# Constant rows by transfers, a set-up in parts, the maxima's parts on POOL, the probabilities on ACT, and a new order of steps

**Trace summary.** How to read it: one execution, slowest core, us unless ns; L and a number is a source line. 1 busy time by engine, 2 the same in 40 slices (tenths; PEclk the granted TensorE clock), 3 DMA queues, 4 the chain that set the end, 5 groups by cost and what they waited for, 6 DMA issues and landing times.

```text
span 449.4 us, 7711 instructions
## 1 busy us (share of the span) xinstructions
PE 334.0 (74%) x2896; PEld 198.6 (44%) x2896; DVE 335.0 (75%) x467; ACT 224.3 (50%) x385; POOL 201.9 (45%) x189
## 2 busy tenths in 40 slices
PE   0044175988888999799889988988997997765470
PEld 0034062453455555456445645554554545334250
DVE  7844347736659999999999999899899748534860
ACT  1020224658827955685578377736745872540000
POOL 8110100014405825762666276537733862773470
PEclk9999659899969999999999999999999998985585
DMA  2210203003211330332033113301230120012001
GB/s 63 89 51 0 64 7 71 1 2 85 79 26 32 87 72 3 71 107 58 1 92 120 27 25 80 84 1 45 74 74 1 33 67 21 15 37 66 15 32 47
DMA packets 13516, 21.66 MB, mean 48 GB/s; under 512 B 5254, under 2 KB 5288, under 8 KB 13480
## 3 DMA queue, kind: packets, MB, share of 16 engines
q1 hardware_dynamic: 13480, 21.17, 17.9%
HBM read 4.38 MB, written 4.19 MB: 19 GB/s over the span
## 4 chain that ended last, share of the span: by engine, by line
PE 47%; DVE 22%; SPq 8%; issue 7%; ACT 5%; DMA 4%; POOL 4%; POOLq 0%; PEldq 0%; DVEq 0%
PE narrow L896 22%; PE wide L896 14%; SPq L351 8%; PE small L896 6%; PE sums L899 4%; DVE stack L647 2%; DMA out_dram<-y_out 2%; DMA stack<-high 2%; DVE kmax L768 2%; DVE gated L851 2%; DVE nqmax L749 2%; DVE stack L649 2%; POOL xhat L481 1%; POOL low L486 1%; PE wide L899 1%
## 5 line engine op out<-in xcount | busy, mean ns | idle before, releaser
L466 POOL TENSOR_TENSOR paired<-gated 128x512 f32<-128x512 f32 x64 | 81.3, 1282 | 69.7 <-PE sums L899 59.6
L851 DVE TENSOR_TENSOR gated<-wide,gates 128x1024 f32<-128x1024 f32 x64 | 75.6, 1217 | 16.2 <-PE wide L896 11.0
L896 PE MATMUL wide<-w_stack,stack 128*128 128x256 f16 (+1 forms) x512 | 61.2, 262 | 14.7 <-DMA stack<-high 6.8
L447 POOL TENSOR_TENSOR xhat<-centered,rstd 128x992 f32<-128x992 f32 x8 | 15.0, 1872 | 124.8 <-PE small L896 90.4
L896 PEld LDWEIGHTS wide<-w_stack,stack 128*128 128x128 f16 x512 | 41.2, 104 | 47.3 <-issue 27.0
L545 ACT ACTIVATE ek<-narrow,wscale 128x512 f32<-128x512 f32 x64 | 40.6, 685 | 21.7 <-PE small L896 11.6
L749 DVE TENSOR_REDUCE nqmax<-wide 128x32 f32<-128x1024 f32 x32 | 38.9, 1219 | 15.4 <-PE wide L896 15.3
L899 PE MATMUL sums<-ident,paired 128*128 128x128 f32 x256 | 42.2, 297 | 10.4 <-POOL paired L466 6.8
L764 DVE TENSOR_TENSOR eq<-eq,wide 128x1024 f32<-128x1024 f32 x32 | 39.0, 1218 | 13.2 <-PE wide L896 13.2
L556 ACT ACTIVATE eq<-narrow,wscale 128x512 f32<-128x512 f32 x64 | 41.1, 681 | 9.7 <-PE narrow L896 9.0
L899 PEld LDWEIGHTS sums<-ident,paired 128*128 128x128 f32 x256 | 31.0, 151 | 25.8 <-POOL paired L466 12.3
(11 more groups left out here) (147 smaller groups left out, 601.7 us busy)
## 6 DMA issues: line engine op xcount, KB each, us to landing
stack<-high SPq DMA_DIRECT2D x128, 64.0 KB, 2.0
x_in<-in_x_dram SPq DMA_DIRECT2D x8, 512.0 KB
stack<-low SPq DMA_DIRECT2D x64, 64.0 KB, 2.0
out_dram<-y_out SPq DMA_DIRECT2D x8, 512.0 KB
w_rows<-in_L_ffn_expert_w_dram SPq DMA_DIRECT2D x3, 32.0 KB
g_col<-in_L_conv_g_ln_dram SPq DMA_DIRECT2D x4, 0.1 KB
w_nat<-in_L_conv_w_qkv_dram SPq DMA_DIRECT2D x1, 48.0 KB
w_rows<-in_L_ffn_router_w_dram SPq DMA_DIRECT2D x3, 1.0 KB
```

Of the source, the lines that this page charges most:

```text
L447: nc.gpsimd.tensor_tensor(xhat[:, b % 2, :, 1:C], centered1[:].rearrange("p (g c) -> p g c", c=C)[:, :, 1:C], rstd1[:].unsqueeze(2).broadc ...
L466: nc.gpsimd.tensor_tensor(paired[:, n % PAIREDS, :, :, :], gated[:, n % GATEDS, 0:E // 2, :, :], gated[:, n % GATEDS, E // 2:E, :, :], ALU ...
L851: nc.vector.tensor_tensor(gated[:, n % GATEDS, :, :, :].rearrange("p e t c -> p t e c"), src.rearrange("p (t e c) -> p t e c", t=4, e=E), ...
L896: return nc.tensor.matmul(dst, lhs, rhs, start=start, stop=stop)
```

**Old kernel.**

| what | value |
|---|---|
| median of three runs | 448.45 us (447.31 to 449.0) |
| the profiled execution: its own time, its span | 451.15 us, 449.4 us |
| PE, DVE, ACT, POOL busy | 334.0, 335.0, 224.3, 201.9 us |
| PE in the 40 slices of the span, tenths | 0044175988888999799889988988997997765470 |
| DVE in the 40 slices | 7844347736659999999999999899899748534860 |

**Task.**

```python
q, k, v = split(W_qkv @ norm(x) + b_qkv)             # 4 heads of 32
q = softmax(q, over the 32 of a head) * 32 ** -0.5
k = softmax(k, over the 4096 positions)
out = (k @ v.T / 4096).T @ q                          # per head
x = x + norm(W_out @ out + b_out) * g
t = norm(x)
p, i = top2(softmax(t @ router_w + router_b)); p = p / sum(p)
y = x + sum of p[n] * (t @ expert_w[i[n]] + expert_b[i[n]])
```

**Patch.**

- DVE sets one tile `ones16` of 32 rows by 1024 to 1, and five transfers on SP's queue copy it, four times side by side, into the rows 96 to 127 of the five stacks. The one for `stack1` slot 0 stands between the loads of batches 1 and 2, the others behind the load of batch 3. PE waits for all five at the end of its set-up.
- `bout_rep` and the four pieces of `g_col` are loaded from ACT's queue. The set-up waits for three weights first (`loaded_first`) and for the rest later.
- The set-up is cut: on DVE `set_up_operands` right after `vsum1` of batch 0 and `set_up_scales` right after `low1` of batch 0, with the four steps on `bout_mean` and `bout_centered` moved into the second. On PE the transposes follow `xt` of batch 0, and the rest follows `xc` of batch 0, ahead of `xt` of batch 2. All of it uses the accumulator `sums` in place of `wide`.
- The two parts of the query maxima (16 pairs of instructions in all) and of the key maxima (8 pairs) are made on POOL. DVE keeps the reductions (`kred` is the last of the key's).
- In place of DVE's four steps at the end of `route`, ACT takes a logarithm, an exponential and a scaling after its exponential, and POOL makes `g2`. New waits: DVE's `query_max` and `one1` and ACT's probabilities wait for the readers of what they overwrite, and POOL's `gates` for the experts of the batch before.
- The layouts with a step of two elements become dense. All steps of `AT` are new. In one round of the new order DVE does `kmax` and `qmax` of a batch together, before `low1` of the next batch; on POOL the query's parts stand behind `xhat3` of the batch before, half by half (`xhat3` 0, `qparts` 0, `low3` 0, `xhat3` 1, `qparts` 1), and `kparts` behind one pair addition; on PE `attend`, `var2`, `cent3`, `var3` of a batch stand among `kmax` and `qmax` of the next.

```diff
-PERIOD, STEPS = 2817, range(86931)
+PERIOD, STEPS = 2113, range(45496)
...
-    "kparts": (41629,),
-    "qmax_dve": (39234, 39351, 39471, 41608),
-    "low1": (38757,),
...
+    "kred": (22872,),
+    "qmax_dve": (22233, 22233, 22440, 22532),
+    "low1": (20576,),
...
+    "qparts": (24647, 25216),
+    "kparts": (26022,),
...
-SETUP = {'pe': 22774, 'dve': 36226, 'act': 36195}
+SETUP = {'transposes': 10766, 'maxima': 13490, 'operands': 19378, 'scales': 20577, 'act': 20541}
...
-        nqmax = sb("nqmax", [P, 2, 16 * HEADS, 2])
+        nqmax = sb("nqmax", [P, 2, 16 * HEADS])
...
+            def fill_ones(stack):
+                sp.dma_start(stack[96:P, :].rearrange("c (j i) -> c j i", j=J),
+                             ones16[96:P, :].unsqueeze(1).broadcast_to([P - 96, J, N // J])).then_inc(ones_copied, 16)
...
-            for b in range(1, XINS):
+            load(1)
+            sp.wait_ge(ones_made, 1)
+            fill_ones(stack1[:, 0, :])
+            for b in range(2, XINS):
                 load(b)
+            for k in range(1, STACKS):
+                fill_ones(stack1[:, k, :])
+            for k in range(2):
+                fill_ones(stack3[:, k, :])
...
+            def query_max_parts(b, half):
+                c = query_steps
+                pool.wait_ge(wide_free, wide_turn["qmax", b, 2 * half + 1] + 1)
+                if b > 0:
+                    pool.wait_ge(narrow_full, narrow_turn["qrows", b - 1, half] + 1)
+                c.inc(nc.gpsimd.tensor_copy(qmax_nat[:, half, 0, :], nqmax[:, half, :]))
+                c.wait()
+                nc.gpsimd.tensor_tensor(qmax_nat[:, half, 1, :], nqmax[:, half, :], qmax_nat[:, half, 0, :],
+                                        ALU.subtract).then_inc(qmax_nat_ready, 1)
...
                 pool.wait_ge(probs_ready, b + 1)
+                pool.wait_ge(picked, b + 1)
+                c.inc(nc.gpsimd.tensor_tensor(g2[:], g1[:], e2[:], ALU.mult))
...
+            nc.scalar.dma_start(bout_rep[:, :], b_out.partition_broadcast(P)).then_inc(loaded, 16)
...
+                c.inc(nc.scalar.activation(e2[:], gap[:], ACT.Exp, scale=wscale[:, 2:3]))
+                c.wait()
+                c.inc(nc.scalar.activation(den[:], e2[:], ACT.Ln, bias=1.0))
+                c.wait()
+                c.inc(nc.scalar.activation(den[:], den[:], ACT.Exp, scale=-1.0))
+                c.wait()
+                nc.scalar.activation(g1[:], den[:], ACT.Copy, scale=wscale[:, 1:2]).then_inc(probs_ready, 1)
...
-                for k in range(STACKS):
-                    nc.vector.memset(stack1[96:P, k, :], 1.0).then_inc(stacks_made, 1)
-                for k in range(2):
-                    nc.vector.memset(stack3[96:P, k, :], 1.0).then_inc(stacks_made, 1)
+                nc.vector.memset(ones16[96:P, :], 1.0).then_inc(ones_made, 1)
...
-                elif part == 12:
-                    dve.wait_ge(e2_ready, b + 1)
-                    c.inc(nc.vector.tensor_scalar(den[:], e2[:], 1.0, None, ALU.add))
-                    c.wait()
-                    c.inc(nc.vector.reciprocal(g1[:], den[:]))
-                    c.wait()
-                    c.inc(nc.vector.tensor_scalar(g1[:], g1[:], wscale[:, 1:2], None, ALU.mult))
-                    c.wait()
-                    nc.vector.tensor_tensor(g2[:], g1[:], e2[:], ALU.mult).then_inc(probs_ready, 1)
```

More of the change, by code:

```diff
@@ new lines @@
+    "qexp": (15513, 15537, 15645, 15669, 15669, 15692, 15871, 16376),
+    "xt": (10747, 10765),
+    "z": (16389, 17067),
+    "qrows": (15446, 15605),
+    "attend": (17137, 17200),
+    "var2": (17166, 17204),
+    "cent3": (17240, 17341),
+    "var3": (17299, 17449),
+    "kexp": (16023, 16024, 16272, 16272, 16389, 16507, 16757, 17043),
+    "bc": (16717, 16737, 17120, 17123),
+    "experts": (19362, 19418, 19554, 19872, 20114, 20114, 20508, 20509),
+    "kmax": (15065, 15087, 15512, 15602),
@@ new lines @@
+    "qmax": (15114, 15114, 15276, 15339),
+    "xc": (13489,),
+    "router": (18507,),
+    "krow": (15773,),
+    "sums": (16679, 16712, 16712, 16788, 17061, 17062, 17065, 17065),
+    "mix": (17101,),
+    "out": (19826, 19914, 20293, 20438, 20514, 20661, 21387, 21389),
+    "root1_act": (17139,),
+    "high3": (22060, 22577),
+    "high1": (18500,),
+    "e2": (23701,),
+    "logit_act": (23471,),
+    "qexp_act": (20541, 20542, 21216, 21217, 21217, 21217, 21217, 21236),
+    "xt_act": (15212, 15213),
@@ new lines @@
+    "square1": (15963,),
+    "z_act": (21296, 21478),
+    "qrows_act": (20018, 21187),
+    "attend_act": (21610, 21739),
+    "var2_act": (21693, 21755),
+    "cent3_act": (21776, 21827),
+    "var3_act": (21813, 22068),
+    "kexp_act": (21219, 21219, 21234, 21234, 21404, 21459, 21462, 21477),
+    "vsum1": (19377,),
+    "context": (23770,),
+    "mixed": (23936,),
+    "kadd": (23161,),
+    "y": (27422, 28436),
+    "bc_dve": (23726, 23885, 24010, 24051),
+    "experts_dve": (26611, 26614, 26672, 27267, 27418, 27419, 27633, 27633),
@@ new lines @@
+    "kmax_dve": (21981, 22183, 22688, 22688),
+    "kred": (22872,),
+    "qmax_dve": (22233, 22233, 22440, 22532),
+    "low1": (20576,),
+    "route": (25761, 25761, 25765, 25765, 25838, 25838, 25841, 25841, 25964, 26049, 26077, 26133),
+    "qparts": (24647, 25216),
+    "kparts": (26022,),
+    "gates": (28655,),
+    "pairs": (28857, 29971, 30301, 30306, 30357, 30357, 30357, 30704),
+    "low3": (27230, 27594),
+    "xhat3": (26759, 27264),
+    "x2": (26597, 26699),
+    "scale1": (22005,),
@@ L489, in _ @@
             for step in STEPS:
+                for b, half in due("qparts", step):
+                    query_max_parts(b, half)
+                for b, _ in due("kparts", step):
+                    key_max_parts(b)
                 for b, _ in due("gates", step):
@@ L505, in _ @@
         def _(act):
+            nc.scalar.dma_start(bout_rep[:, :], b_out.partition_broadcast(P)).then_inc(loaded, 16)
+            for j in range(J):
+                nc.scalar.dma_start(g_col[C * j:C * j + C, :], g_ln.unsqueeze(1),
+                                    allow_slow_non_contiguous=True).then_inc(loaded, 16)
             nc.scalar.preload_act_table_set("natural_log_exp_and_others")
@@ L616, in _ @@
                 for b, _ in due("e2", step):
-                    second_exp(b)
+                    probabilities(b)
                 for b, _ in due("logit_act", step):
@@ L865, in _ @@
             for step in STEPS:
[L866 to L867 removed]
+                if step == SETUP["operands"]:
+                    set_up_operands()
+                if step == SETUP["scales"]:
+                    set_up_scales()
                 for b, _ in due("vsum1", step):
@@ L883, in _ @@
                     key_max(b, u)
-                for b, _ in due("kparts", step):
-                    key_max_parts(b)
+                for b, _ in due("kred", step):
+                    key_max_all(b)
                 for b, u in due("qmax_dve", step):
@@ L1093, in _ @@
             for step in STEPS:
-                if step == SETUP["pe"]:
-                    set_up()
+                if step == SETUP["transposes"]:
+                    set_up_transposes()
+                if step == SETUP["maxima"]:
+                    set_up_maxima()
                 for b, u in due("qexp", step):
```

151 lines of the change are left out of this document (80 added, 71 removed).

**Forecast.** DVE was taken to set the pace (95% of a 42.2 us round), PE close behind. Gains of 23 (start), 1.5, 9.5, 2 and 4 (drain) sum to 40 off the 449.4 span; forecast 409 us, own range 402 to 416, overall 394 to 429.

**After the run.** Change in run time: -9.7%.

The changed kernel takes 404.82 us (median of four runs, 404.4 to 406.5), the kernel before 448.73 beside it: a ratio of 0.9034, 95% interval 0.9 to 0.9067. The prediction said 409 (402 to 416). The profiled execution's span is 404.6 us, 44.8 shorter than before; its own time is 406.5.

What follows compares the result with a forecast made beforehand.

Steps and rivals of the forecast that it cites:

- The start: Up to batch 0's last key reduction: shorter fills and a cut set-up move it from 72.6 to 49.5 us, gaining 23.
- it has landed by about 8.0: Start: first load of x, 524 kB at 92 GB/s, lands by 8.0 us; PE starts there, not at 22.92.
- I take the lower end: Start: the five constant-row copies fit beside the loads at 1.0 us each and cost nothing; upper end 9 us later.
- The rounds: Steady rounds: PE fills 96% of a round, 39.8 us in place of 42.2, a gain of 2.4 each.
- 3.69: Rounds: us per batch that DVE loses by the moved casts, subtractions and probability steps, falling from 40.15 to 36.5.
- PE's work is unchanged at 38.16: Rounds: PE stays busy 38.16 us a round, so a round cannot fall under 38.2.
- the shorter steps add a little: 4: Drain: three experts' gatings (3 x 1.22) already lie ahead of the last key reduction; with shorter steps, 4 us gained.
- Start only: Rival, chance 0.20: POOL holds DVE's remaining small steps, rounds stay at 42.2 us; median 421 to 424.
- Transfers hold the start: Rival, chance 0.13: copies run behind the loads until 36 us, so the start gains 14, not 23; median 418.
- The floor: Rival, chance 0.12: PE never waits and rounds fall to 38.2 us; median 397.
- Slower: Rival, chance 0.09: PE waits at qrows for POOL's late query parts, 7.2 us a round; 459, deciding from 5.7 a round.
- No effect: Rival, chance 0.03: the new order costs 5.7 us a round by smaller waits, eating the start's gain; time stays.

Runs made afterwards that it cites:

- Run 11: Changed kernel with each of the first four loads of x cut into four transfers of 32 rows: 400.21 us, ratio 0.8866.
- Run 12: Changed kernel with first loads in four, and on PE batch 0's transposes before xt of batch 1, xt of batch 2 before the set-up's last wait: 391.58 us, 0.8723.
- run 2: Changed kernel with its new division of work, but in the old order of steps: 425.08 us, ratio 0.949.
- run 3: Only the new start, with old work in the old order of steps: 433.54 us, ratio 0.9661.
- run 1: Changed kernel with the maxima's parts and probabilities back on DVE in old layouts, new order kept: 422.98 us, ratio 0.9436.
- Run 8: Changed kernel without six steps of route on VectorE that break ties between equal logits: 403.73 us, ratio 0.896.
- run 7: Changed kernel with only the four steps of the probabilities back on VectorE: 409.26 us, ratio 0.9118.
- run 5: Changed kernel with only the maxima's parts back on VectorE, layout with a step of two: 419.97 us, ratio 0.9309.
- run 6: Changed kernel with the maxima's parts back on VectorE, in the dense layout: 419.66 us, ratio 0.9349.
- run 9: Changed kernel with one more POOL addition of 512 columns ahead of each half of the query's parts: 418.46 us, ratio 0.9286.

**Why the prediction was right, and where it was not.**

**The start: the mechanism held, the size was 6 us off.** Three steps failed. The first is "it has landed by about 8.0": I took the queue's rate from 2 to 8 us, 92 GB/s, for that of the load alone, but the queue also moved the weights, and from 1 to 10.3 us it made 76 GB/s in the old start and 75 in the new one. `x` came at 10.33, 2.3 us late. The second is that the second load was not priced at all: at 22.45 it cost PE 3.85 us more. It is issued at 10.06, behind the small weights, and takes another 12.4 us. The third is "I take the lower end" for the copies. They were to hide beside the loads at 1.0 us each; the last one landed 21.7 us after its issue, at 39.3, and PE stood 1.97 us for it behind `w_stack`.

These add up to 8.1 us, and the key logits came 7.9 us late (42.88 for 35), since the spacing between was near the forecast: fill 30.20 (24.1), `w_stack` 37.36 (32.0), then the wait and `xt` of batch 2. From there to the last key reduction it took 12.9 us and not 14.5. Run 11 gives back 7.5 us by the ratios (0.9034 - 0.8866, of some 449): cutting the loads also brings the copies' landing ahead of `w_stack`, so the 2 us of the third step are in it. Run 12's order of `xt` and `xc` gives 6.4 more.

**The rounds: 38.97 us for 39.8, for a partly wrong reason.** Two terms were mis-sized. First, VectorE fell by 5.7 us a round and not by 3.69. I took means over all eight batches, while in the round itself the removed steps were longer (the key's subtraction 1.19 us for a mean of 0.46, the scaling of `g1` 1.08 for 0.56). Two steps that stayed became short as well, `gap` and `mixb` (1.27 us each in the old round, 0.19 now), and one became long: `tie2`, which starts beside a scaling of POOL and goes on through part of the addition behind it.

```profile
181.68 1.86 POOL L479 TENSOR_TENSOR xhat<-centered,rstd 128x992 f32<-128x992 f32 x1 [5.78 <-PE small L934]
181.87 1.95 DVE L873 TENSOR_TENSOR tie<-logit,top 128x256 f32<-128x256 f32 x1
```

Second, "PE's work is unchanged at 38.16" made a floor that is none: the same work is busy for 36.45 us now. The new order did it. A piece of `bc` is four matmuls of 32 rows, two on each of two of PE's four groups of 32 rows; the next piece uses the other two groups. In the old order pieces stand apart, and two matmuls start together. In the new `AT` two pieces follow each other directly, and four matmuls start within 0.02 us. A piece before, and two pieces after:

```profile
199.48 1.13 PE L896 MATMUL wide<-zrec,headrows 32*128 32x512 f32 x4
...
178.15 1.14 PE L934 MATMUL wide<-zrec,headrows 32*128 32x512 f32 x8
```

Eight take as long as four, so `bc` is busy for 2.3 us of a round and not 4.5 (19.0 and 37.0 over the kernel). It is the order alone: 4.5 in runs 2 and 3, which have the old one, and 2.3 in run 1. In the old order with the new work (run 2) the rounds were 39.75, as forecast; that the new order went below is a gain that the prediction did not contain.

The reason itself, that VectorE's length set the pace, holds only in part. Run 8 took 2.2 us more off it and the round did not move; run 7 put 0.85 us back and it grew by 0.3. The parts of the maxima cost far more (runs 5 and 6: 2.2 to 2.5 us a round for some 2.7 us of VectorE's time). One reason can be their place, between the reductions and whatever VectorE does next. The old kernel's chain of waits had it, and I did not read it there:

```profile
223.55 1.23 DVE nqmax L749
...
224.80 0.21 DVE qmax_nat L756
...
225.03 1.29 DVE qmax_nat L758
226.33 2.27 DVE kmax L768 x2
```

On POOL the parts are off the chain. But a plainer reason fits the same runs: that the longer of VectorE and PE sets the round. In the changed kernel and in runs 7 and 8 VectorE is busy for 34.5, 35.3 and 32.3 us of a round, less than PE's 36.3 to 36.5; in runs 5 and 6, with the parts back, it is 37.4, more than PE. Whether 2.7 us more on VectorE, put elsewhere in the round, would cost as much as the parts do was not tried, so place and length are not told apart.

**The drain: the failed step is "the shorter steps add a little: 4".** It was 14.5. Runs 1 to 3 give 12 of them to the order alone. In the new order a batch is through sooner after its maxima: from batch 4's last key reduction to its second residual it took 351.71 - 228.63 = 123.1 us before and 307.38 - 207.00 = 100.4 after. I counted instructions ahead of the last reduction and did not read the depth of the pipe, which the steps of `AT` show.

**The rivals.** *Start only* fell: VectorE is 34.47 us in a round. Its mechanism is real, and it works the other way: small steps left on VectorE are held by POOL (1.25 and 1.31 us in run 5), and moved to POOL they escape. The Trainium skill (GPSIMD Engine Reference, "1. Specifications") has the shared interfaces, and the trace agrees; what was wrong is that I let more small work on POOL count against VectorE. *Transfers hold the start* came nearer in the start than the forecast did: the copies were to end at 36 and the fill to follow, with a gain of 14; the last copy landed at 39.3, and the gain was 16.9. But of what was lost the loads cost most, and the copies 2 us. *The floor* came near in the rounds (38.97 for 38.2), but not by PE running without a wait. *Slower* was far away: PE does wait once POOL's parts come late (run 9), by some 1.3 us a round there and not the 5.7 that decide. *No effect* fell with the order's 10.6 us.

**What to carry to other kernels.**

A step's price on a shared engine is its length in the round where it stands; whether it counts must be read from the chain of waits and from the length of the other engines: 2.7 us of small held steps were worth 2.2 to 2.5 us a round, 2.2 us of `route` nothing. Another engine's busy time is a floor only for the order in which it was measured. Read a software pipeline's depth beside its period, since the drain pays for it once and here gave more than four rounds did. In a start, follow each first transfer from its issue to its landing, above all one that a wait for several counts in, and each engine's first steps in queue order: cutting four loads and moving two steps gave 14 us more by the ratios.

**What the hardware showed that was not expected.**

- A cast of one 128x64 operand on VectorE was held as long as POOL's operation beside it (1.25 and 1.31 us), and the dense layout did not shorten the mean over the kernel (989 ns with a step of two, 1059 dense); POOL makes it in 0.24 us. `spread`, one operand of 128x128 with a constant, took 2.51 us at 2.53 us beside POOL's constants, and 0.62 in run 11. I had looked for holding only in instructions of two inputs. The Trainium skill (SBUF — State Buffer, "Who interferes with whom") names copies, casts and steps with a constant among those that can take the shared pair of ports; the trace agrees.
- With the first load of 512 KB in one transfer the DMA engines were busy for a third of the time until it landed, and with four transfers of 128 KB for 0.56, at 124 GB/s for 75; the small weights are in both.
- Four matmuls of 32 rows took 1.13 us, and eight in direct succession, on all four groups of 32 rows, 1.14. By this `bc` is busy for 2.2 us a round less, with the same matmuls.
- One copy of 256 KB from SBUF to SBUF, issued behind three loads of 512 KB and four copies, landed 21.7 us after its issue; with the loads cut in four, 6.5 us.
